# Softmax maxima of the last attention layer: from single full-height products to row-tiled groups of four heads, with three pairs of PSUM banks in rotation

## The chip, the cores and the metric

The kernel runs on the 8 cores of one Trainium2 chip. Each core holds one image of the batch, 256 channels by 1024 positions, from the first layer to the last; the cores exchange nothing. The metric is the device time of the slowest core in microseconds (us). Before the change, three runs gave a median of 346.78 us (346.71, 346.78 and 384.39).

## The reference, cut to what matters

Four attention layers follow each other. The change touches the last alone, which has 8 heads of 32 channels:

```python
tokens = x.reshape(B, C, N).transpose(0, 2, 1)
qkv = (tokens @ w_proj + b_proj).reshape(B, N, NUM_HEADS, 3 * HEAD_DIM)
q, k, v = jnp.split(qkv, 3, axis=-1)
attn = jnp.einsum('bihd,bjhd->bijh', q, k) * SCALE
attn = jax.nn.softmax(attn, axis=2)
res = jnp.einsum('bijh,bjhd->bihd', attn, v).reshape(B, N, NUM_HEADS * HEAD_DIM)
out = res @ w_out + b_out + tokens
```

The softmax subtracts something near the largest score of each query before the exponential. Any value close to that maximum gives the same softmax, since it cancels in the division.

## The kernel before, in words

**Precision.** Factors are kept in two parts, a high one that TensorE takes at its fast rate and a low one that holds the rest. In the last layer, the high parts of queries and keys (`qk3[g][part][0]`) lie with head `hd` on partitions 32·hd to 32·hd+31, four heads to a tensor. DMAs also lay them out as stacks (`stacks`): for each head, 96 rows (high, high and low parts), so that one product over 96 rows is a score in full precision. Row 96 of the query stack holds minus the maximum of that query, and row 96 of the key stack holds ones, so the score comes out with the maximum already taken off.

**Blocks and steps.** The layer is cut into 4 blocks: two groups of 4 heads (`HG`), times two halves of 512 queries. A block has 8 steps (`NT`), one for each tile of 128 keys, so there are 32 steps. A step s consists of

- 4 scores on PE (`score3`, L770), one per head: 128 keys by 512 queries into one bank of PSUM;
- 4 exponentials on ACT (`exp3`, L1036), each from its bank into `probs3`, which has 5 buffers;
- the products with the values (`weigh3`, L781) for the step before, s-1, four heads side by side in `PV_BANK`; they wait for all 4 exponentials of that step;
- in some steps, the denominators (`denominators`, L788): pairs of steps are added up on POOL (L1138), late ones on DVE (L1431, L1439), and a product with ones takes the sum. They fall in steps 4, 6, 8 and so on to 22, then in 26 and 30.

**Maxima.** The maxima of a block must be known before its first score. For block 0 they come from `first_maxima` (L720 on PE, L1394 on DVE): four products of 32 rows each, one per head, on four row groups of the array, from the high parts alone, and two reductions over two banks each. For blocks 1 to 3, `row_max3` makes 96 single products over 96 rows of the stacks (L743), each reduced by DVE alone (L1381), through three banks of their own, 5 to 7. They are spread over the steps, up to 5 in a step at first and 4 later, one behind each score; the last falls in step 19. When a block's maxima are complete, DVE joins the halves (L1387), PE turns them (`turn_max3`, L750), ACT copies and negates them (`copy_rows`, L1019), and SP puts them into row 96 of the stack by DMA (`place_rows`, L414). This happens in step 5 of the block before.

**Banks.** Scores rotate over 3 banks (0, 1, 2) while there are maxima, and over 4 after that. Bank 3 takes the values, bank 4 the denominators.

**Order.** Each engine runs its own list in program order and waits on semaphores. On PE a step is written as score, maximum, score, maximum, ..., then the values of the step before, the denominators if due, and the turning if due. ACT's list in a step is 4 exponentials, then (in step 8) a copy of the output weights (L1065), a rounding of finished heads (L1058) in steps 14, 22 and 29, a copy of the accumulated values out of `PV_BANK` (`copy_heads`, L1042) in steps 8, 16 and 24, and the copy of the turned maxima. The values of step 8, 16 or 24 cannot start before `copy_heads` is done.

Line numbers of rows are those of the kernel before: L438 is the helper for three-part products.

## Time and profile before

| what | value |
|---|---|
| runs | 346.71, 346.78, 384.39 us |
| profiled execution, device time | 347.27 us |
| its span on the slowest core (7) | 345.4 us, granted clock 0.998 |
| spans of the 8 cores | 343.1 to 345.4 us |
| PE busy | 332.0 us (96%), 1883 matmul rows |
| DVE busy | 237.5 us (69%) |
| ACT busy | 169.9 us (49%) |
| POOL busy | 142.2 us (41%) |
| L1381, single maxima on DVE, 96 | 59.4 us, 680 ns each |
| L743, single maxima on PE, 96 | 39.6 us, 419 ns each |
| L770, scores on PE, 128 | 49.0 us, 424 ns each |

The 347.27 us are the device time of the profiled execution; the span runs from its first instruction to its last, 1.9 us less. Times in the rows count from the span's start. A matmul's length is its latency, not its rate: matmuls overlap, so the distance between two starts tells what one costs. A product in plain fp32, as those with the values, shows as two rows, so four heads are eight rows. PEld is the loading of weights. The 32 steps run from about 226 to 331 us of the span.

### The profile page before, as it was taken

Reading aid. Unit: us, or ns where it says so; the run is one execution under the profiler, and the core shown is the slowest. Engines: PE = TensorE matmul, PEld = TensorE weight load, DVE = VectorE, ACT = ScalarE, POOL = GpSimd, SP = SyncE. Lnnn points to the kernel's source line nnn. Section 1 sums busy time; section 2 is a strip of 40 time slices with the busy share of each in tenths; the row PEclk is TensorE's granted clock in tenths of the full one; section 3 lists DMA queues with packets and bytes.
Section 4 is the critical chain, followed back from the end, with each engine's and each line's share of the span. In section 5 each row is a group of like instructions: output and inputs, shape, how many; then the busy total and the mean of one; then the engine's idle time right before and its main releaser. Section 6 shows DMA issues by size and latency. Waiting matters only on the chain.

```text
span 345.4 us, 4860 instructions; the slowest of 8 cores (343.1 to 345.4 us)
## 1 busy us (share of the span) xinstructions
PE 332.0 (96%) x1883; PEld 232.6 (67%) x1883; DVE 237.5 (69%) x364; ACT 169.9 (49%) x313; POOL 142.2 (41%) x97
## 2 busy tenths in 40 slices
PE   8999999999999999998799999999999999999993
PEld 6888887889787878877599767745444454433341
DVE  2666789454956894635975389498777777728972
ACT  1442465310734653334874314566555476678920
POOL 0222556200015563001892625467656776760310
PEclk9999999999999999999999999999999999999999
DMA  6730000000000000000000034578000000000002
GB/s 206 265 87 1 2 0 3 0 0 2 0 2 0 2 2 0 0 2 0 0 2 3 0 99 114 129 174 200 21 0 2 0 1 2 0 4 0 0 32 91
DMA packets 7239, 12.49 MB, mean 36 GB/s; under 512 B 1616, under 2 KB 2832, under 8 KB 7216
## 3 DMA queue, kind: packets, MB, share of 16 engines
q1 hardware_dynamic: 6736, 11.64, 12.2%
q0 software_dynamic: 192, 0.39, 0.5%
q8 instruction: 15, 0.25, 0.3%
q10 hardware_dynamic: 288, 0.15, 0.2%
q14 instruction: 8, 0.07, 0.1%
HBM read 4.80 MB, written 1.05 MB: 17 GB/s over the span
## 4 chain that ended last, share of the span: by engine, by line
PE 80%; DVE 13%; ACT 4%; issue 1%; POOL 0%; ACTq 0%; DVEq 0%
PE banks L438 33%; PE banks L770 10%; PE banks L781 9%; PE banks L743 6%; PE banks L585 5%; PE banks L788 4%; PE banks L658 3%; DVE row_max L1277 2%; DVE full_max L1279 2%; DVE half_max L1381 2%; PE banks L704 2%; DVE turned L1285 2%; ACT probs L929 2%; PE banks L706 1%; DVE bias L1275 1%
## 5 line engine op out<-in xcount | busy, mean ns | idle before, releaser
L1381 DVE TENSOR_REDUCE half_max<-banks 128x1 f32<-128x512 f32 x96 | 59.4, 680 | 20.0 <-PE banks L743 20.0
L438 PE MATMUL banks<-turned,v_hi 128*128 128x512 f32 (+1 forms) x240 | 63.3, 353 | 0.0
L770 PE MATMUL banks<-turned 97*128 97x512 f32 x128 | 49.0, 424 | 0.3 <-ACT h L1036 0.3
L1094 POOL TENSOR_TENSOR rden<-den,neg_one 128x1 f32<-128x1 f32 x24 | 13.0, 540 | 81.6 <-ACT probs L929 81.6
L1096 POOL TENSOR_TENSOR probs<-probs,rden 128x1024 f32<-128x1024 f32 x24 | 45.4, 1894 | 1.9
L438 PEld LDWEIGHTS banks<-turned,v_hi 128*128 128x128 f32 x240 | 41.2, 189 | 5.8 <-issue 0.7
L770 PEld LDWEIGHTS banks<-turned 97*128 97x128 f32 x128 | 23.2, 188 | 28.6 <-issue 13.0
L438 PE MATMUL banks<-turned,v_lo 128*128 128x512 f32 (+1 forms) x120 | 41.7, 348 | 0.0
L929 ACT ACTIVATE probs<-banks,bias 128x1024 f32<-128x1024 f32 x24 | 26.8, 1118 | 29.2 <-DVE bias L1280 25.3
L743 PE MATMUL banks<-turned 96*128 96x512 f32 x96 | 39.6, 419 | 0.5 <-DVE half_max L1381 0.3
L1285 DVE TENSOR_TENSOR turned<-banks,turned 128x512 fp32r<-128x512 f32 x48 | 30.8, 682 | 12.4 <-ACT turned L935 12.4
L935 ACT ACTIVATE turned<-banks 128x512 fp32r<-128x512 f32 x48 | 26.3, 596 | 22.4 <-PE banks L585 22.3
L585 PE MATMUL banks<-ident_mean,probs 128*128 128x128 f32 x192 | 25.7, 275 | 2.3 <-DVE turned L1285 2.3
L585 PEld LDWEIGHTS banks<-ident_mean,probs 128*128 128x128 f32 x192 | 21.6, 140 | 7.3 <-issue 3.6
L438 PE MATMUL banks<-h_hi,u_hi 128*128 128x512 f32 x64 | 25.8, 404 | 0.0
L743 PEld LDWEIGHTS banks<-turned 96*128 96x128 f32 x96 | 18.1, 189 | 10.7 <-DVE half_max L1381 8.0
L438 PE MATMUL banks<-h_hi,u_lo 128*128 128x512 f32 x64 | 25.0, 391 | 0.0
L438 PE MATMUL banks<-h_lo,u_hi 128*128 128x512 f32 x64 | 25.0, 390 | 0.0
L438 PEld LDWEIGHTS banks<-turned,v_lo 128*128 128x128 f32 x120 | 22.7, 189 | 2.9
L1277 DVE TENSOR_REDUCE row_max<-banks 128x1 f32<-128x1024 f32 x16 | 19.5, 1221 | 6.9 <-PE banks L438 6.9
L1295 DVE SCALAR_TENSOR_TENSOR xa<-banks,o_b,xa 128x512 f32<-128x512 f32 (+1 forms) x13 | 9.2, 709 | 20.9 <-PE banks L438 20.9
L1394 DVE TENSOR_REDUCE half_max<-banks 128x2 f32<-128x1024 f32 x16 | 18.5, 1216 | 5.3 <-PE banks L720 5.2
(199 smaller groups left out, 637.5 us busy)
## 6 DMA issues: line engine op xcount, KB each, us to landing
turned<-u_lo SPq DMA_DIRECT2D x24, 64.0 KB, 2.0
turned<-v_lo SPq DMA_DIRECT2D x12, 128.0 KB, 2.3
turned<-v_hi SPq DMA_DIRECT2D x12, 128.0 KB, 2.3
turned<-u_hi SPq DMA_DIRECT2D x18, 64.0 KB, 2.0
xa<-in_x SPq DMA_DIRECT2D x2, 512.0 KB, 6.8
raw<-in_w SPq DMA_DIRECT2D x4, 256.0 KB, 5.4
raw<-in_w SPq DMA_DIRECT2D x2, 512.0 KB, 6.7
out<-xa SPq DMA_DIRECT2D x4, 256.0 KB, 2.7
```

Of the source, the lines that this page charges most:

```text
L438: ins = mm(dst, lhs[i], rhs[j], start=first and n == 0, stop=last and n == 2)
L585: ins = nc.tensor.transpose(turn_bank(half)[:, j, :], probs[:, it % PB, tile(half * TCH + j)], ident)
L743: mm(max_bank(c), stacks[g][0][0:ST, ch, hd, tile(t)], stacks[g][1][0:ST, half, hd, :], start=True, stop=True).then_inc(max3_made, 1)
L770: mm(dst, stacks[g][1][0:ST + 1, jt // TCH, hd, tile(jt % TCH)], stacks[g][0][0:ST + 1, ch, hd, :], start=True, stop=True).then_inc(ring3_ ...
L781: ins = mm(banks[D * hd:D * (hd + 1), PV_BANK, :], v3[:, jt, (n // NCH * HG + hd) * D:(n // NCH * HG + hd + 1) * D], probs3[s % PB3][:, hd ...
L929: run(probs[:, it % PB, :], pair(2 * (it % 2)), ACT.Exp, bias=bias[:, it:it + 1], scale=SCALE_C if l < 2 else 1.0, accum_out=den[:, it:it ...
L935: run(turned_half(0, it, half), turn_bank(half), ACT.Copy).then_inc(turned_hi[l], 1)
L1096: tt(probs[:, it % PB, :], probs[:, it % PB, :], rden[:, it:it + 1].to_broadcast([P, N]), ALU.mult).then_inc(p_done[l], 1)
L1277: link(nc.vector.tensor_reduce(row_max[:, at], pair(2 * (it % 2)), AX_X, ALU.max))
L1285: tt(turned_half(1, it, half), turn_bank(half), turned_half(0, it, half).bitcast(F32), ALU.subtract).then_inc(turned_lo[l], 1)
L1381: nc.vector.tensor_reduce(half_max[:, n % 2, m // NCH, m % NCH:m % NCH + 1], max_bank(c), AX_X, ALU.max).then_inc(max3_done, 1)
L1394: nc.vector.tensor_reduce(of_heads[:, at:at + 2, t], banks[:, first:first + 2, :], AX_X, ALU.max).then_inc(first_done, 1)
```

## The change

What is changed, in the order of the diff:

- The singles are gone. A group (`group_maxima`) is one tile of 128 queries against one half of 512 keys for four heads, made as block 0's are: four products of 32 rows on four row groups, from the high parts, then two DVE reductions over two banks. There are 24 groups for blocks 1 to 3. Group 0 stands between the last projections of the layer; group s+1 stands at the head of step s, up to step 22.
- Three pairs of banks, (0, 1), (4, 5) and (6, 7), rotate. In step s, group s+1 fills the pairs s mod 3 and s+1 mod 3; the scores of heads 0 and 1 take the third pair; the scores of heads 2 and 3 take the pair s mod 3 once DVE has reduced it. Values move to bank 2, denominators to bank 3.
- PE's step is now: group, scores of heads 0 and 1, values of the step before, denominators if due, scores of heads 2 and 3. From step 23 all four scores stand first, in banks 0, 1, 4, 5.
- The turning and the copy of maxima move from step 5 of a block to its step 7, the turning between group and first score, the copy ahead of the step's exponentials. The turned maxima use the bank of that step's second score (bank 6 in step 23).

```diff
-PV_BANK, DEN_BANK, MAX_BANK = 3, 4, 5
-MAX_BANKS = 3
+BLOCK_GROUPS = NCH * TCH
+MAX_GROUPS = (BLK - 1) * BLOCK_GROUPS
+PV_BANK, DEN_BANK, PROJ_BANK = 2, 3, 6
+BANK_PAIRS = ((0, 1), (4, 5), (6, 7))
...
-ROWS_AT = 5
+ROWS_AT = NT - 1
...
-        UNIT_BANKS = (0, 1, 0, 1, 0, 1, 0, 1, 0, 1, 7, 4)
+        UNIT_BANKS = (0, 1, 0, 1, 0, 1, 0, 1, 0, 4, 5, 3)
...
+        def max_pair(group, of):
+
+            return BANK_PAIRS[(group - 1 + of) % len(BANK_PAIRS)]
+
+        def ring_bank(kind, of, hd):
+
+            if kind == "rows":
+                return PROJ_BANK if of == BLK - 1 else ring_bank("score", NT * of - 1, 1)
+            if of + 1 >= MAX_GROUPS:
+                return (0, 1, 4, 5)[hd]
+            return (*BANK_PAIRS[(of + 2) % len(BANK_PAIRS)], *BANK_PAIRS[of % len(BANK_PAIRS)])[hd]
+
+        RING_BANK = [ring_bank(*use) for use in RING]
...
+            def group_maxima(group):
+
+                n, t, half = 1 + group // BLOCK_GROUPS, group % BLOCK_GROUPS // NCH, group % NCH
...
+                if group == 0:
                     pe.wait_ge(first_done, 2 * NCH * TCH)
+                    pe.wait_ge(unit_hi, len(UNITS) - LATE)
+                    pe.wait_ge(unit_full, qk_before(len(UNITS) - LATE))
+                else:
+                    pe.wait_ge(max3_done, 2 * group)
+                    if group == 1:
+                        pe.wait_ge(unit_full, qk_before(len(UNITS) - 1))
+                    else:
+                        pe.wait_ge(ring3_free, ring("score", group - 2, 1)[0] + 1)
+                if group == BLOCK_GROUPS:
+                    pe.wait_ge(unit_hi, len(UNITS))
+                for hd in range(HG):
+                    rows = slice(D * hd, D * (hd + 1))
+                    ins = mm(banks[:, max_pair(group, hd // 2)[hd % 2], :], qk3[g][0][0][rows, tile(ch * TCH + t)], qk3[g][1][0][rows, chunk(half)],
+                             start=True, stop=True)
+                    if hd % 2:
+                        ins.then_inc(max3_made, 1)
...
+                    if STACKS[POOL_STACK] == ("q", g, (ch,)):
+                        pe.wait_ge(pool_stacked, 3 * POOL_HEADS * DMA)
+                    pe.wait_ge(*stack_of("q", g, ch))
+                    for key_chunk in range(NCH):
+                        pe.wait_ge(*stack_of("k", g, key_chunk))
                     pe.wait_ge(ones_placed, g + 1)
                     pe.wait_ge(rows_placed[n], DMA)
                 use, dst = ring("score", s, hd)
                 before = ring_before(use)
                 if before:
                     pe.wait_ge(ring3_free, before)
-                if use == four_from:
-                    pe.wait_ge(max3_done, (BLK - 1) * SINGLES)
+                if hd == 2 and s + 1 < MAX_GROUPS:
+                    pe.wait_ge(max3_done, 2 * (s + 1) + 1)
                 mm(dst, stacks[g][1][0:ST + 1, jt // TCH, hd, tile(jt % TCH)], stacks[g][0][0:ST + 1, ch, hd, :], start=True, stop=True).then_inc(ring3_full, 1)
...
-            for n in range(len(UNITS) - LATE, len(UNITS)):
+            convolve3(len(UNITS) - LATE)
+            group_maxima(0)
+            for n in range(len(UNITS) - LATE + 1, len(UNITS)):
                 convolve3(n)
-            for c in range(maxima_before(0)):
-                row_max3(c)
             for s in range(STEPS3):
                 n, jt = s // NT, s % NT
-                maxima = list(maxima_by(s))
-                for hd in range(HG):
+                ahead = range(2) if s + 1 < MAX_GROUPS else range(HG)
+                if s + 1 < MAX_GROUPS:
+                    group_maxima(s + 1)
+                if jt == ROWS_AT and n + 1 < BLK:
+                    turn_max3(n + 1)
+                for hd in ahead:
                     score3(s, hd)
-                    for c in maxima[hd:hd + 1]:
-                        row_max3(c)
-                for c in maxima[HG:]:
-                    row_max3(c)
                 if s:
                     weigh3(s - 1)
                 for g in sums_at(s):
                     denominators(g)
-                if jt == ROWS_AT and n + 1 < BLK:
-                    turn_max3(n + 1)
+                for hd in range(len(ahead), HG):
+                    score3(s, hd)
...
                 n, jt = s // NT, s % NT
+                if jt == ROWS_AT and n + 1 < BLK:
+                    copy_rows(n + 1)
                 exp3(s)
...
+            def group_maxima(group):
+                n, t, half = 1 + group // BLOCK_GROUPS, group % BLOCK_GROUPS // NCH, group % NCH
+                of_heads = half_max[:, n % 2, :, half].rearrange("p (h t) -> p h t", h=HG)
+                for of in range(2):
+                    dve.wait_ge(max3_made, 2 * group + of + 1)
+                    first = max_pair(group, of)[0]
+                    nc.vector.tensor_reduce(of_heads[:, 2 * of:2 * of + 2, t], banks[:, first:first + 2, :], AX_X, ALU.max).then_inc(max3_done, 1)
+                if group % BLOCK_GROUPS == BLOCK_GROUPS - 1:
+                    dve.wait_ge(max3_done, 2 * (group + 1))
                     join_halves(n)
...
             for s in range(STEPS3):
                 n, jt = s // NT, s % NT
-                maxima = list(maxima_by(s))
+                if s + 1 < MAX_GROUPS:
+                    group_maxima(s + 1)
                 if s % 4 == 0 and s // 4 - 1 in QUADS:
                     carry_pair(s // 4 - 1)
...
-                for c in maxima[0:2]:
-                    row_max3(c)
...
-                for c in maxima[2:]:
-                    row_max3(c)
```

PE, one whole step before the change (step 2). `L770` are scores, `L743` single maxima, `L781` the values of step 1 (whose probabilities are in `probs`); `ring3_free` counts what ACT has taken out of the banks, `max3_done` what DVE has reduced:

```order
L770 MATMUL banks<-turned 128x512 [waits ring3_free]
L743 MATMUL banks<-turned 128x512 [waits max3_done]
L770 MATMUL banks<-turned 128x512 [waits ring3_free]
L743 MATMUL banks<-turned 128x512 [waits max3_done]
L770 MATMUL banks<-turned 128x512 [waits ring3_free]
L743 MATMUL banks<-turned 128x512 [waits max3_done,stacked3]
L770 MATMUL banks<-turned 128x512 [waits ring3_free]
L743 MATMUL banks<-turned 128x512 [waits max3_done] x2
L781 MATMUL banks<-probs,raw 32x512 [waits ring3_free]
L781 MATMUL banks<-probs,raw 32x512 x3
```

PE, the same step after the change. `L734` is the row-tiled group, `L763` a score, `L774` the values:

```order
L734 MATMUL banks<-u_lo,u_hi 128x512 [waits ring3_free,max3_done]
L734 MATMUL banks<-u_lo,u_hi 128x512 x3
L763 MATMUL banks<-turned 128x512 [waits ring3_free] x2
L774 MATMUL banks<-probs,raw 32x512 [waits ring3_free]
L774 MATMUL banks<-probs,raw 32x512 x3
L763 MATMUL banks<-turned 128x512 [waits max3_done,ring3_free]
L763 MATMUL banks<-turned 128x512 [waits ring3_free]
```

Between the second and the third score now stand the values of the step before, and the maxima stand in one group ahead of the first score.

PE after the change, steps 7 and 8, where the maxima of block 1 are turned (`L744`) and the block's first score (`L763` with `rows_placed1`) comes up:

```order
L734 MATMUL banks<-v_lo,v_hi 128x512 [waits unit_hi,ring3_free,max3_done]
L734 MATMUL banks<-v_lo,v_hi 128x512 x3
L744 MATMUL banks<-ident_mean,head_max 16x128 [waits ring3_free,head_max_made]
L763 MATMUL banks<-turned 128x512 [waits ring3_free] x2
L774 MATMUL banks<-probs,raw 32x512 [waits ring3_free]
L774 MATMUL banks<-probs,raw 32x512 x3
L763 MATMUL banks<-turned 128x512 [waits max3_done,ring3_free]
L763 MATMUL banks<-turned 128x512 [waits ring3_free]
L734 MATMUL banks<-v_lo,v_hi 128x512 [waits ring3_free,max3_done]
L734 MATMUL banks<-v_lo,v_hi 128x512 x3
L763 MATMUL banks<-turned 128x512 [waits ones_placed,stacked2,rows_placed1,stacked1,ring3_free,stacked3,pool_stacked]
```

Before, the same turning (`L750`) stood behind the values at the end of step 5, with two whole steps between it and the first score of the next block. Now it stands ahead of the scores of step 7, the last step of the block.

## Rows read from the trace of the kernel before

**Rows 1.** The page's span and its chain that ended last, by engine

```profile
span 345.4 us, 4860 instructions; the slowest of 8 cores (343.1 to 345.4 us)
...
PE 80%; DVE 13%; ACT 4%; issue 1%; POOL 0%; ACTq 0%; DVEq 0%
```

**Rows 2.** Busy time by stretch: steps 0 to 20, then the rest

```profile
core 7: us, PE busy (x) PEld busy (x) DVE busy (x) ACT busy (x) POOL busy (x), PEclk, DMA share, GB/s
226.24:304.28 78.04, 77.54 (x414) 37.22 (x414) 60.80 (x103) 46.71 (x91) 53.17 (x15) 1.00 0.18 42
304.28:332.00 27.72, 27.72 (x163) 10.69 (x161) 21.56 (x11) 24.03 (x48) 7.42 (x5) 1.00 0.01 1
```

**Rows 3.** Timeline of ACT (start, length, engine, line), steps 0 and 21 to 24

```profile
226.24 2.34 ACT L1036 ACTIVATE h<-banks 128x512 f32<-128x512 f32 x4 [0.54 <-PE banks L770]
...
304.28 2.07 ACT L1036 ACTIVATE probs<-banks 128x512 f32<-128x512 f32 x4 [1.48 <-PE banks L770]
...
306.60 2.07 ACT L1036 ACTIVATE raw<-banks 128x512 f32<-128x512 f32 x4
308.52 0.65 ACT L1058 ACTIVATE h_hi<-raw 128x512 fp32r<-128x512 f32 x1
309.58 2.06 ACT L1036 ACTIVATE probs3a<-banks 128x512 f32<-128x512 f32 x4 [0.41 <-PE banks L770]
311.70 2.06 ACT L1036 ACTIVATE probs3b<-banks 128x512 f32<-128x512 f32 x4
```

**Rows 4.** Timeline of PE, values and denominators and what follows them

```profile
235.37 1.06 PE L781 MATMUL banks<-probs,raw 128*32 128x512 f32 x8
236.36 0.50 PE L770 MATMUL banks<-turned 97*128 97x512 f32 x1
236.70 0.40 PE L743 MATMUL banks<-turned 96*128 96x512 f32 x1
...
242.44 1.06 PE L781 MATMUL banks<-probs3a,raw 128*32 128x512 f32 x8
243.32 1.04 PE L788 MATMUL banks<-h,ones 128*32 128x512 f32 x8
244.29 0.50 PE L770 MATMUL banks<-turned 97*128 97x512 f32 x1
```

**Rows 5.** Timeline, the exponential that follows the score at 236.36

```profile
236.90 0.60 ACT L1036 ACTIVATE probs3a<-banks 128x512 f32<-128x512 f32 x1 [1.48 <-PE banks L770]
```

**Rows 6.** Timelines of ACT and PEld: a score and the values after an exponential

```profile
314.10 2.12 ACT L1036 ACTIVATE h<-banks 128x512 f32<-128x512 f32 x4
316.27 0.19 PEld L770 LDWEIGHTS banks<-turned 97*128 97x128 f32 x1 [0.30 <-ACT h L1036]
316.69 0.16 PEld L781 LDWEIGHTS banks<-h,raw 128*32 128x32 f32 x8 [0.24 <-issue]
```

**Rows 7.** Timeline, row-tiled maxima of block 0 on PE and their two-bank reductions

```profile
200.14 4.61 DVE L1394 TENSOR_REDUCE half_max<-banks 128x2 f32<-128x1024 f32 x4
...
205.23 0.39 PE L438 MATMUL banks<-turned,v_lo 128*128 128x512 f32 x1
205.54 0.51 PE L720 MATMUL banks<-u_lo,u_hi 32*128 32x512 f32 x4
205.98 0.50 PE L704 MATMUL banks<-h_hi,w_qkv_hi 128*128 128x512 f32 x1
```

**Rows 8.** Timelines and DMA issues: turned maxima, heads copy, POOL's pair sum, placed rows

```profile
247.73 0.38 PE L750 MATMUL banks<-ident_mean,head_max 128*16 128x128 f32 x2
248.09 4.57 POOL L1138 TENSOR_TENSOR probs3b<-probs3b,h 128x2048 f32<-128x2048 f32 x1 [3.37 <-PE banks L781]
248.15 0.27 ACT L1019 ACTIVATE u_w_lo<-banks 16x128 fp32r<-16x128 f32 x1 [1.16 <-PE banks L750]
...
259.64 0.60 ACT L1042 ACTIVATE probs<-banks 128x512 f32<-128x512 f32 x1 [0.48 <-PE banks L781]
...
turned<-u_w_lo SPq DMA_DIRECT2D x2, 8.0 KB, 2.7
```

More of the change, by code:

```diff
@@ L309, in ring_before @@
             return max((n + 1 for n in range(use) if RING_BANK[n] == RING_BANK[use]), default=0)
-        def maxima_before(s):
-            return min(MAX_FIRST + (STEP_MAX + 1) * s, STEP_MAX * (s + LEAD), (BLK - 1) * SINGLES)
-        def maxima_by(s):
-            return range(maxima_before(s), maxima_before(s + 1))
-        WIDE_FROM = min(s for s in range(STEPS3) if maxima_before(s) == (BLK - 1) * SINGLES) + 1
-        four_from = RING.index(("score", WIDE_FROM, 0))
-        RING_BANK = [n % RING3 if n < four_from else (MAX_BANK, 0, 1, 2)[(n - four_from) % 4] for n in range(len(RING))]
-        def max_bank_number(c):
-            return MAX_BANK + c % MAX_BANKS
-        def max_bank(c):
-            return banks[:, max_bank_number(c), :]
         def row_bank(n):
@@ L334, in proj_bank @@
         def proj_bank(t):
-            return banks[:, MAX_BANK + 1 + t, :]
+            return banks[:, PROJ_BANK + t, :]
         def rows_turned(n):
@@ L722, in first_maxima @@
                         ins.then_inc(first_made, 1)
-            def row_max3(c):
-                n, m = 1 + c // SINGLES, c % SINGLES
-                hd, t, half = m // (NCH * TCH), m // NCH % TCH, m % NCH
+            def group_maxima(group):
+                n, t, half = 1 + group // BLOCK_GROUPS, group % BLOCK_GROUPS // NCH, group % NCH
                 g, ch = n // NCH, n % NCH
-                by_pool = STACKS[POOL_STACK] == ("q", g, (ch,))
-                if m == (POOL_HEADS * NCH * TCH if by_pool else 0):
-                    pe.wait_ge(*stack_of("q", g, ch))
-                if m == 0:
-                    if by_pool:
-                        pe.wait_ge(pool_stacked, 3 * POOL_HEADS * DMA)
-                    for key_chunk in range(NCH):
-                        pe.wait_ge(*stack_of("k", g, key_chunk))
-                if c == 0:
-                    pe.wait_ge(first_done, 2 * NCH * TCH)
-                if max_bank_number(c) == UNIT_BANKS[len(UNITS) - 2] and c < MAX_BANKS:
-                    pe.wait_ge(unit_full, qk_before(len(UNITS) - 1))
-                if c >= MAX_BANKS:
-                    pe.wait_ge(max3_done, c - MAX_BANKS + 1)
-                mm(max_bank(c), stacks[g][0][0:ST, ch, hd, tile(t)], stacks[g][1][0:ST, half, hd, :], start=True, stop=True).then_inc(max3_made, 1)
+                if group == 0:
+                    pe.wait_ge(first_done, 2 * NCH * TCH)
+                    pe.wait_ge(unit_hi, len(UNITS) - LATE)
[14 more added lines that the diff above has]
+                        ins.then_inc(max3_made, 1)
             def turn_max3(n):
@@ L815, in project @@
                 elif t == 0:
-                    pe.wait_ge(max3_done, (BLK - 1) * SINGLES)
+                    pe.wait_ge(max3_done, 2 * MAX_GROUPS)
+                    pe.wait_ge(*rows_copied(BLK - 1))
                 for group in groups:
@@ L1069, in _ @@
                     copy_heads(n - 1)
-                if jt == ROWS_AT and n + 1 < BLK:
-                    copy_rows(n + 1)
         @block.gpsimd
@@ L1460, in _ @@
             join_halves(0)
-            for c in range(maxima_before(0)):
-                row_max3(c)
+            group_maxima(0)
             for s in range(STEPS3):
                 n, jt = s // NT, s % NT
-                maxima = list(maxima_by(s))
+                if s + 1 < MAX_GROUPS:
+                    group_maxima(s + 1)
                 if s % 4 == 0 and s // 4 - 1 in QUADS:
```

20 lines of the change are left out of this document (1 added, 19 removed).

## The prediction, as put on record

> **What bounds the kernel now.** I read the page's chain first: PE holds 80% of the span [rows 1]. Then the busy time by stretch: through steps 0 to 20, 78.04 us, PE is busy 77.54 us while DVE has 60.8 and ACT 46.7; after that PE is still at 27.72 of 27.72, but ACT is now at 24.03 [rows 2]. The granted clock is 1.00 in both. A busy PE is no proof that PE bounds, as matmul lengths are latencies, so I went on to ACT's timeline: the first exponential starts at 226.24, that of step 21 at 304.28, so 21 steps took 3.72 us each, and ACT worked 2.07 us of each [rows 3]. From step 23 on a step can be as short as 2.12 us (309.58 to 311.70), ACT without a gap [rows 3]. So up to step 20 PE's list of eight or nine products, values and denominators sets the pace, and later ACT does. The change takes work from the first part and must not disturb the second.
>
> **What it removes.** 96 single products at a distance of about 0.24 us (236.70 is 0.34 behind 236.36 after a change of shape, later ones less) and 96 reductions on DVE. It adds 24 groups. A group is priced by block 0's: it starts 0.31 us behind the start of the full-height product ahead of it, and the next full-height product starts 0.44 us later; its four products show as one block of 0.51 us, so they run side by side [rows 7]. Four or five singles, 0.95 to 1.2 us, become 0.44 us. By this alone PE would win 96 x 0.24 - 23 x 0.75 = 6 us, where 0.75 is 0.31 + 0.44.
>
> **What it adds: a loop through ACT.** This is the heart of the sum. Before, all four scores of a step stand ahead of the values of the step before, so ACT has four exponentials to do while PE does values and denominators. Now the scores of heads 2 and 3 stand behind the values, and the values wait for the exponentials of heads 2 and 3 of the step before. Nothing overlaps in that circle. I follow it from the start of a third score, t = 0:
>
> - the third exponential starts at 0.54 (236.36 to 236.90 [rows 4, 5]);
> - the fourth follows 0.49 later (four take 2.07, one 0.60: 1.47 / 3) and ends 0.60 after that, at 1.63 [rows 3, 5];
> - the second score of the next step needs the fourth bank: PE's load comes 0.05 after the exponential's end (314.10 + 2.12 = 316.22 against 316.27), at 1.68 [rows 6];
> - the values start 0.42 behind that score (316.27 to 316.69), at 2.10 [rows 6];
> - the next third score starts 0.99 behind the values (235.37 to 236.36), at **3.09**; with denominators 1.85 (242.44 to 244.29), at **3.95** [rows 4].
>
> The group of maxima lies inside the wait: fourth score at 0.34, group at 0.65, PE free at 1.09, first score due before 1.34. DVE's own circle is 0.51 for the group, 0.04 to see it, two reductions at 1.15 of which the last takes 1.22, and 0.05 back: 2.97 [rows 6, 7]. That is under 3.09, so DVE does not bind, by 0.12.
>
> Steps 1 to 22 are 12 without and 10 with denominators: 12 x 3.09 + 10 x 3.95 = **76.6 us**.
>
> **Start.** Group 0 uses DVE while it had nothing to do. I leave the first exponential at 226.24, its score at 225.70; group 1 then stands at 225.26, its first reduction ends 0.51 + 0.04 + 1.22 later, and the first third score starts at 227.1.
>
> **Turned maxima in step 7 of a block.** The turning uses the bank of the second score, so it waits for the fourth exponential at 1.63; PE to ACT takes 0.42 (247.73 to 248.15), the copy 0.27 [rows 8]; the second score comes at 2.42 in place of 1.68: 0.74 us, in steps 7 and 15, **1.5 us**. The placed row lands 2.7 us after its DMA is issued [rows 8], at 2.37 + 0.05 + 2.7 = 5.1; the next block's first score is due when the third bank is free, 1.19 into a step of 3.83, at 5.0. So the landing is just hidden, with nothing to spare. On SP the placing stands behind the stacks as before, which are long laid out by then.
>
> **Copies on ACT.** The copy of the accumulated values (0.60 [rows 8]) stands behind the four exponentials of steps 8 and 16, and the values wait for it: about 0.15 in step 16, and 0.65 in step 8, where the copy of the output weights, which I take as long as the rounding's 0.65 [rows 3], is ahead of it: **0.8 us**. The rounding in steps 14 and 22 delays only exponentials of heads 0 and 1, whose cover is the values; with that cover gone it would cost 0.5 each.
>
> **POOL.** A pair sum of 4.57 us [rows 8] must fit into two steps, 7.0 us; it is due two steps later. Nothing.
>
> **End of the stretch.** 227.1 + 76.6 + 1.5 + 0.8 = 306.0 for the third score of step 22, whose fourth exponential ends at 307.6. Before it ended at 306.60 + 2.07 = 308.7 [rows 3]. So the stretch wins 1.0 us. Then ACT rounds to 308.1 and copies the last turned row to 308.4, and starts step 23 (309.58 before). But that row was placed two steps earlier before; now it lands 2.7 later, at 311.1, and the first exponential of step 24 starts at 311.7, where it started at 311.70 [rows 3]. The win is given back there. The rest is the same list: **no change**. Against the profiled execution's own 347.27 us the sum gives 347.3; the median of the runs is 0.5 below, so 346.8 us.
>
> **A rule against the change.** On DVE a group costs two reductions at 1.15 us [rows 7], 2.3 us in a step, and ACT's 2.07 us in a step stay as they are [rows 3]: each alone is under the step. The Trainium skill, TensorEngine Tiling, section "PSUM Bottleneck", says that tiling makes TensorE faster but not the emptying of PSUM, which may become the bound. By that rule the gain on PE would end at DVE's or ACT's pace, and the step would be 2.97 us; by the row sums it ends in the circle through ACT, at 3.09, close by but for another reason.
>
> **Rivals.** *PE alone sets the pace* (faster). If the exponentials stay off the path, a step is PE's list: 0.34 + 0.31 + 0.44 + 0.34 + 0.42 + 0.99 = 2.84, or 3.70 with denominators: 12 x 2.84 + 10 x 3.70 = 71.1, 5.5 less, so 341.3; with the 2.3 of turning and copies gone too, 339.0. For it: ACT is busy only 60% of a step [rows 2]. Against it: values cannot start before the fourth exponential, whatever PE does. 0.12.
>
> *The group is not side by side* (slower). Place: between fourth and first score. Four products in a row would take 0.34 + 0.24 + 0.24 + 0.31 = 1.13 in place of 0.44; 0.25 of that is free (1.34 - 1.09), so 0.44 x 22 = 9.7 us, 356.5. It costs from 0.69 us per group on, and over 2% from 1.0. Against it: the block of 0.51 [rows 7]. 0.07.
>
> *The granted clock falls* (slower). PE would now stand idle about half a microsecond in each step. If it ran at the lower of its two levels (1.2 in place of 2.4 GHz), the 0.99 of the values alone could double, so 20 us or more, above 366. The rows hold 1.00 also where ACT sets the pace [rows 2]. The Trainium skill, TensorE: Matmul & The Clock Gate, section "A second HAM failure mode: psum-queue depth-cycling", tells of a kernel that cycled banks, idled briefly between groups, and swung between the levels. 0.03.
>
> *The change does less than it says*: the stacks or the last projections hold the first steps back and not the maxima; the start then slips by up to 2 us, 348.8, no change. 0.05.
>
> **How the numbers follow.** The forecast, no change, has 0.73. Its own ends: start to exponential 0.04 shorter and turning and copies free (-0.9, -2.3), the row landing not felt (-1.0), 342.6; start to exponential 0.10 longer (309.58's step has such a start), DVE's 0.12 used up, a row late in each block, 2.2 + 1.4 + 1.5, 351.9. With half of the faster rival inside, the range is **342.0 to 352.5**. Two per cent, about what can be told from no change, is 6.9 us: below 339.9 or above 353.7. Faster by more than that: 0.05 of the first rival and 0.03 of errors in the circle, 0.08. Slower: 0.07, 0.03 and 0.03 for a circle longer by 0.3, 0.13. Within: 0.79.
>
> **What would show it.** Right: step pitch near 3.1 and 4.0 us by turns, the values' weights waiting for ACT, ACT idle ahead of heads 0 and heads 2, DVE idle a little in each step, the fourth exponential of step 22 near 307.6, the start of step 24 late behind step 23. Wrong: a pitch under 3.0 in steps without denominators (faster), or groups longer than 0.7 us, or PE waiting for DVE ahead of groups (slower).

## The result: 1.2% slower, and where it shows

The changed kernel takes 350.98 us (median of four runs, 350.83 to 351.16) against 346.75 us for the one before. The ratio is 1.0116, with a 95% interval of 1.0102 to 1.0131. So it is 4.2 us slower, well outside the spread of its own runs, but under the 2% that I had called a difference. The profiled execution took 351.16 us, the one before 347.27 us [rows 1 is its span]. Some executions, such as the one of 384.39 us before the change, took 6% or more longer because cores of one die ran at a lower clock; the ranges and ratios given below leave them out.

The sum predicted what a step costs. The time is that of the slowest core, so the first view of the changed kernel is that of its cores:

```profile
core 0: 344.4 us, clock 1.000
core 1: 348.7 us, clock 0.979
core 2: 349.4 us, clock 0.979
```

Cores 0, 3, 5 and 6 need 343.1 to 344.4 us, mean 343.75. The same view of the kernel before has 343.1 to 345.4 us, mean 344.7, with a clock of 0.997 or more on every core. Cores 1, 2, 4 and 7 need 348.6 to 349.4 us, mean 348.9, and their mean granted clock is 0.979. So against the kernel before, the changed kernel is 1 us faster on four cores and 4 us slower on the other four, which end 5 us behind the first four. The busy time by stretch shows when, on core 2:

```profile
core 2: us, PE busy (x) PEld busy (x) DVE busy (x) ACT busy (x) POOL busy (x), PEclk, DMA share, GB/s
226.00:228.80 2.80, 1.75 (x9) 0.64 (x9) 2.36 (x2) 2.67 (x6) 2.62 (x3) 1.00 0.44 105
228.80:242.60 13.80, 13.80 (x47) 4.39 (x48) 7.07 (x6) 5.91 (x11) 7.75 (x2) 0.51 0.87 200
242.60:256.00 13.40, 12.78 (x74) 4.20 (x72) 8.68 (x9) 7.86 (x15) 9.12 (x2) 0.99 0.11 24
```

PEclk is 1.00, then 0.51 from 228.8 to 242.6, then 0.99: the lower of TensorE's two levels (1.2 GHz), once, for 13.65 us by the clock's own records, and the full level before and after. Just before the fall, PE was busy for only 1.75 of 2.80 us. (Core 0 shows the same 1.75 from 226.0 to 228.8, and its clock stayed at 1.00.) The timelines of PE, PEld and DVE there (start, length, engine, line, and in brackets the idle time ahead and what ended it):

```profile
226.28 0.73 PE L763 MATMUL banks<-turned 97*128 97x512 f32 x2
226.38 2.36 DVE L1378 TENSOR_REDUCE half_max<-banks 128x2 f32<-128x1024 f32 x2 [1.17 <-PE banks L734]
227.66 0.73 PE L763 MATMUL banks<-turned 97*128 97x512 f32 x2 [0.65 <-DVE half_max L1378]
228.79 0.19 PEld L734 LDWEIGHTS banks<-u_lo,u_hi 32*128 32x128 f32 x4 [0.83 <-DVE half_max L1378]
228.80 0.53 PE L734 MATMUL banks<-u_lo,u_hi 32*128 32x512 f32 x4 [0.40 <-ACT h L1030]
229.25 1.22 PE L763 MATMUL banks<-turned 97*128 97x512 f32 x2
230.40 1.94 PE L774 MATMUL banks<-h,raw 128*32 128x512 f32 x8
```

226.28 to 228.80 is step 0. Its third score waits 0.65 us for the first reduction of group 1 on DVE, and the next group waits 0.40 us for the second one, which ends at 226.38 + 2.36 = 228.74. (PE's row puts that wait down to ACT. But by the code group 2 waits for these reductions and for the second exponential alone, long done by then, and the row of its weights names DVE.) From 229.25 on everything is longer: two scores show 1.22 us where core 0 shows 0.73, values 1.94 where core 0 has 1.06. The circle through ACT is then longer too: the exponentials of heads 2 and 3 start 4.9 us apart in place of 3.1 (ACT's timeline, core 2).

```profile
233.10 1.09 ACT L1030 ACTIVATE probs<-banks 128x512 f32<-128x512 f32 x2 [1.93 <-PE banks L763]
238.00 1.09 ACT L1030 ACTIVATE raw<-banks 128x512 f32<-128x512 f32 x2 [1.93 <-PE banks L763]
...
317.22 2.06 ACT L1030 ACTIVATE probs3b<-banks 128x512 f32<-128x512 f32 x4 [0.70 <-PE banks L763]
```

The last line is step 24's. On core 0 those exponentials start at 311.83; 5.4 us are lost.

### The profile page after: what moved, and what is told of

Same layout as the page of the kernel before. It is cut to its first block, busy times and chain, and to the rows that moved or that the text cites. A ratio compares the mean times of both kernels' runs of the same rounds, so it can differ in the third digit from the quotient of the medians.

```text
span 349.4 us, 4854 instructions; the slowest of 8 cores (343.1 to 349.4 us)
## 1 busy us (share of the span) xinstructions
PE 333.7 (96%) x1883; PEld 220.8 (63%) x1883; DVE 235.5 (67%) x316; ACT 171.0 (49%) x313; POOL 140.8 (40%) x97
## 4 chain that ended last, share of the span: by engine, by line
PE 78%; DVE 13%; ACT 5%; issue 2%; POOL 0%; DVEq 0%
PE banks L430 33%; PE banks L763 13%; PE banks L774 9%; PE banks L577 5%; PE banks L781 3%; PE banks L650 3%; PE banks L734 3%; DVE row_max L1271 2%; DVE full_max L1273 2%; PE banks L696 2%; DVE turned L1279 2%; ACT probs L923 2%; PE banks L698 1%; DVE bias L1269 1%; PE banks L712 1%
## 5 line engine op out<-in xcount | busy, mean ns | idle before, releaser
L1378 DVE TENSOR_REDUCE half_max<-banks 128x2 f32<-128x1024 f32 x48 | 56.6, 1221 | 31.8 <-PE banks L734 31.3
L763 PE MATMUL banks<-turned 97*128 97x512 f32 x128 | 52.5, 482 | 2.3 <-ACT probs3a L1030 1.1
L763 PEld LDWEIGHTS banks<-turned 97*128 97x128 f32 x128 | 22.4, 199 | 45.0 <-issue 15.6
L1391 DVE TENSOR_REDUCE half_max<-banks 128x2 f32<-128x1024 f32 x16 | 18.5, 1217 | 5.3 <-PE banks L712 5.2
L1030 ACT ACTIVATE probs<-banks 128x512 f32<-128x512 f32 x28 | 15.1, 611 | 8.7 <-PE banks L763 8.7
L1030 ACT ACTIVATE h<-banks 128x512 f32<-128x512 f32 x28 | 15.1, 612 | 5.6 <-PE banks L763 5.4
```

Of the source, the lines that this page charges most:

```text
L763: mm(dst, stacks[g][1][0:ST + 1, jt // TCH, hd, tile(jt % TCH)], stacks[g][0][0:ST + 1, ch, hd, :], start=True, stop=True).then_inc(ring3_ ...
L1030: run(probs3[s % PB3][:, hd, :], src, ACT.Exp, scale=SCALE_D).then_inc(ring3_free, 1)
L1378: nc.vector.tensor_reduce(of_heads[:, 2 * of:2 * of + 2, t], banks[:, first:first + 2, :], AX_X, ALU.max).then_inc(max3_done, 1)
L1391: nc.vector.tensor_reduce(of_heads[:, at:at + 2, t], banks[:, first:first + 2, :], AX_X, ALU.max).then_inc(first_done, 1)
```

## What the cores at full clock say of the steps

Core 0 held 1.00 throughout, so its rows measure the terms of the sum. ACT's timeline, exponentials of heads 2 and 3 of steps 0, 2 to 4, 6 to 9 and 22, and the whole step 24:

```profile
228.04 1.09 ACT L1030 ACTIVATE h<-banks 128x512 f32<-128x512 f32 x2 [0.16 <-PE banks L763]
...
234.35 1.08 ACT L1030 ACTIVATE raw<-banks 128x512 f32<-128x512 f32 x2 [0.71 <-PE banks L763]
237.46 1.08 ACT L1030 ACTIVATE probs3a<-banks 128x512 f32<-128x512 f32 x2 [0.83 <-PE banks L763]
241.41 1.08 ACT L1030 ACTIVATE probs3b<-banks 128x512 f32<-128x512 f32 x2 [1.62 <-PE banks L763]
...
248.49 1.08 ACT L1030 ACTIVATE probs<-banks 128x512 f32<-128x512 f32 x2 [1.62 <-PE banks L763]
...
252.42 1.08 ACT L1030 ACTIVATE raw<-banks 128x512 f32<-128x512 f32 x2 [0.69 <-PE banks L763]
...
256.38 1.08 ACT L1030 ACTIVATE probs3a<-banks 128x512 f32<-128x512 f32 x2 [1.55 <-PE banks L763]
...
260.15 1.08 ACT L1030 ACTIVATE probs3b<-banks 128x512 f32<-128x512 f32 x2 [0.70 <-PE banks L763]
...
307.49 1.08 ACT L1030 ACTIVATE raw<-banks 128x512 f32<-128x512 f32 x2 [1.62 <-PE banks L763]
...
311.83 2.06 ACT L1030 ACTIVATE probs3b<-banks 128x512 f32<-128x512 f32 x4 [0.70 <-PE banks L763]
```

Without denominators 234.35 to 237.46 is 3.11 us (3.09 in the sum); with them, to 241.41, 3.95 (3.95). Step 7 with the turning takes 252.42 - 248.49 = 3.93, so the turning adds 0.82 (0.74). Step 9, which carries the delay of the copies, takes 260.15 - 256.38 = 3.77, 0.66 more (0.65). The turning in step 15 cost 0.81, the copy in step 16 delayed step 17 by 0.14 (0.15). From step 0 to 22 the circle took 79.45 us where the sum had 78.9.

DVE shows a little idle time in each step, as forecast: its reductions took 1221 ns each and it waited for the groups on PE.

```profile
L1378 DVE TENSOR_REDUCE half_max<-banks 128x2 f32<-128x1024 f32 x48 | 56.6, 1221 | 26.6 <-PE banks L734 26.0
```

## The experiments

**Two theories for the 4.2 us.** *A, the start:* before, step 0 had five single maxima between its scores, so PE hardly stopped (core 0 shows no wait from 226.70 to 229.69); now it has two waits and little work, the clock falls there, and the rest of the kernel is as forecast. *Its rival, the circle:* the short waits for ACT in every step bring the clock down, and it comes down wherever the cores happen to be. A says that work in step 0 alone mends it. The rival says that it doesn't, and that work in later steps does.

**Work in step 0.** Six products whose results nobody uses, in step 0 alone: four behind the scores of heads 0 and 1, two behind those of heads 2 and 3.

```diff
                 for hd in ahead:
                     score3(s, hd)
+                if s == 0:
+                    pe.wait_ge(rows_done, 1)
+                    fill(4)
...
+                if s == 0:
+                    fill(2)
```

> The changed kernel with six more full-height products, results unused, into the still unused bank of the values in step 0: four behind the scores of heads 0 and 1, two behind those of heads 2 and 3, where PE stood idle for 1.0 and 0.5 us. Theory A (the loss is the granted clock, lowered on some cores because PE has too little work in step 0; cores at clock 1.000 were at 343.1 to 344.4 us against 344.9 before): no core falls below 0.995, all cores end between 343 and 345.5, the slowest gives about 346.5 us, as before the change or 0.3 under it. Rival B (the low work of steps 1 to 3, which have no denominators, lowers the clock): still some cores at 0.98 and 350.5 to 351 us. Rival C (the loss is in the steps themselves and the clock only goes along with it): 351 us or, with the products' own time, more.

Measured: 346.81 us (median of ten, 345.98 to 349.39), ratio to the kernel before 0.9978 (0.9944 to 1.0012). PE's timeline of core 0, step 0:

```profile
225.13 0.72 PE L763 MATMUL banks<-turned 97*128 97x512 f32 x2
225.69 1.08 PE L768 MATMUL banks<-turned 96*128 96x512 f32 x4
226.61 0.62 PE L763 MATMUL banks<-turned 97*128 97x512 f32 x2
227.07 0.64 PE L768 MATMUL banks<-turned 96*128 96x512 f32 x2
227.63 0.50 PE L734 MATMUL banks<-u_lo,u_hi 32*128 32x512 f32 x4
```

No wait is left. Seven of the eight cores span 343.5 to 344.8 us at 0.999 or 1.000, as the undisturbed cores of the changed kernel did. Core 3 spans 347.6 at 0.990, but its fall, 6.83 us long, is elsewhere (columns as above):

```profile
10.00:20.00 10.00, 8.07 (x33) 6.73 (x32) 6.38 (x19) 3.79 (x7) 2.33 (x7) 0.74 0.63 184
```

That is the start of the program, which neither version of step 0 touches. Three of the ten runs had such a core (0.988 or 0.990; 348.9 to 349.4 us), and so had five of the 17 runs of the kernel before that were taken beside them (349.2 to 349.8 us); where theirs lay, no profile shows. The 4.2 us are gone with six products in one step: theory A. The products themselves cost nothing: cores at 0.998 or more have a mean span of 343.9 us with them and without.

**Work in steps 1 to 3 instead.** The changed kernel, with the first score of steps 1 to 3 made three times.

```diff
+                for _ in range(2 if hd == 0 and 0 < s < 4 else 0):
+                    mm(dst, stacks[g][1][0:ST + 1, jt // TCH, hd, tile(jt % TCH)], stacks[g][0][0:ST + 1, ch, hd, :], start=True, stop=True)
```

> The changed kernel with the first score of steps 1, 2 and 3 made three times (two more products in each, six in all), and nothing added in step 0. The circle through ACT leaves room for one such product in a step, the second should cost about 0.24 us in each: 0.7 us. Theory A (step 0 is where the work is missing): the clock still falls on some cores, 351 to 352 us. Rival B (steps 1 to 3): no core falls, 347.0 to 347.5 us.

Measured: 351.49 us (350.57 to 355.87), ratio 1.0111 (1.0081 to 1.014). Not mended. But the falls are shorter: cores 1 and 5 have one of 3.41 us (0.993, spans 346.4 and 346.1), core 3 one of 10.24 us (core 3, columns as above, and a row of its PE timeline):

```profile
228.80:229.20 0.40, 0.15 (x4) 0.15 (x4) 0.20 (x1) 0.40 (x2) 0.40 (x1) 0.85 1.02 220
229.20:229.40 0.20, 0.20 (x4) 0.14 (x4) 0.00 (x0) 0.20 (x1) 0.20 (x1) 0.50 0.74 185
...
229.78 1.22 PE L764 MATMUL banks<-turned 97*128 97x512 f32 x2
```

The fall still begins at the end of step 0's waits, at about 229.1, ahead of the first added product (L764, at 229.78). So the cause is in step 0. What the later work does is to end the longest falls sooner: in seven of the eight runs no core is below 0.984, where every run of the changed kernel has one at 0.979 or 0.980. Why a fall then lasts 3.41 us on two cores and 10.24 on a third stays open. At full clock the added work costs 0.6 us (cores at 0.998 or more have a mean span of 344.5 us, against 343.9 without it), about the 0.7 expected.

**Is there a wait to fill in each step?** On top of the filled step 0, so with the clock out of the way, the first score of each step made twice, and in another kernel the third. The first lies in the wait that the sum left between the group (PE free at 1.09) and the first score (1.34); the third lies on the circle. A rival says that PE's list sets the pace, and then both cost the same. The edit is the one above with another condition (`hd == 2` in the second kernel):

```diff
+                for _ in range(1 if hd == 0 and 0 < s < 23 else 0):
...
```

> With the six products of step 0 as in fill_step0, the score of head 0 is made twice in each of the steps 1 to 22. Theory (the circle third score, exponentials, second score, values, third score sets the pace and the first score has about 0.25 us of slack in it): steps stay at 3.1 and 4.0 us, span within 1 us of that of fill_step0. Rival (PE's list sets the pace): 22 x 0.24 = 5.3 us longer.

> As first_score_twice, but the score of head 2 is made twice in steps 1 to 22 in place of that of head 0: the same number of products. Theory (the circle third score, exponentials, second score, values sets the pace): each lies in the circle, 22 x 0.24 = 5.3 us over fill_step0 in the span of cores at full clock, 349 to 350 us. Rival (PE's list sets the pace): the same as first_score_twice.

Measured, one run each: first score twice 347.0 us, mean span 344.4 (0.5 over the cores at full clock of the kernel with the filled step 0). Third score twice 351.87 us, mean span 349.1. So the same 22 products cost next to nothing ahead of ACT's circle and about 5 us, 0.22 each, on it. PE's timeline of the second, core 1:

```profile
231.16 0.50 PE L764 MATMUL banks<-turned 97*128 97x512 f32 x1
231.51 0.64 PE L765 MATMUL banks<-turned 97*128 97x512 f32 x2
...
234.51 0.50 PE L764 MATMUL banks<-turned 97*128 97x512 f32 x1
```

L764 is the added product, L765 the scores. From 231.16 to 234.51 is 3.35 us, 0.24 more than 3.11. The circle of the prediction is confirmed.

**Does emptying PSUM bind?** The reductions of the maxima read 128 of 512 columns of each bank. This leaves three quarters of the keys out of the maxima of blocks 1 to 3.

```diff
-  nc.vector.tensor_reduce(of_heads[:, 2 * of:2 * of + 2, t], banks[:, first:first + 2, :], ...)
+  nc.vector.tensor_reduce(of_heads[:, 2 * of:2 * of + 2, t], banks[:, first:first + 2, 0:CH // 4], ...)
```

> With the six products of step 0, DVE's reductions of the groups of blocks 1 to 3 read the first 128 of each bank's 512 columns only, so the maxima of these blocks are those of a quarter of the keys. DVE's part of a step shrinks from 2.3 to about 0.8 us. Theory (DVE's circle of 2.97 us does not bind against 3.1): spans within 0.7 us of fill_step0's. Rival (DVE binds, by the rule that emptying PSUM becomes the bound): several us shorter.

```profile
232.06 0.76 DVE L1388 TENSOR_REDUCE half_max<-banks 128x2 f32<-128x256 f32 x2 [2.01 <-PE banks L734]
235.15 0.76 DVE L1388 TENSOR_REDUCE half_max<-banks 128x2 f32<-128x256 f32 x2 [2.34 <-PE banks L734]
```

A pair of reductions now takes 0.76 us, DVE waits over 2 us for each group, and the groups still come 3.09 us apart. The run took 347.48 us, with spans of 343.1 to 345.7 us, mean 344.2. By the Trainium skill, TensorEngine Tiling, section "PSUM Bottleneck", the emptying may become the bound; by these rows it does not in the blocks with a circle through ACT.

**The same gap in the kernel before.** If PE's missing work is the cause, and not the row-tiled products or the new order, the old kernel must show it too. Its five maxima of step 0 go to step 1, which then has ten; nothing else changes.

```diff
+            if s < 3:
+                return range((maxima_before(0), maxima_before(0), maxima_before(2), maxima_before(3))[s], (maxima_before(0), maxima_before(2), maxima_before(3))[s])
             return range(maxima_before(s), maxima_before(s + 1))
```

> The kernel before the change, with the five single maxima of step 0 moved to step 1, so that PE has only the four scores in step 0, with waits between them, and nothing else is touched. Theory (too little work of PE in step 0 lowers the granted clock): on some cores the clock is under 0.995, with a stretch at the lower level that begins within steps 0 to 2, and the slowest core is 3 to 5 us longer than its neighbours. Rival (the clock falls because of the row-tiled products or of the new order of steps): all cores stay at 1.00 and the time is 347 to 348.5 us.

Measured: 349.33 us (348.42 to 352.52), ratio 1.006 (1.002 to 1.01), and a fall on core 7 (columns as above, and a row of its PE timeline):

```profile
226.00:230.00 4.00, 3.47 (x12) 1.78 (x12) 3.00 (x6) 3.47 (x8) 3.81 (x3) 1.00 0.61 145
230.00:234.00 4.00, 3.51 (x9) 1.38 (x8) 4.00 (x7) 1.39 (x3) 1.75 (x1) 1.00 0.90 209
234.00:238.00 4.00, 4.00 (x15) 2.11 (x15) 2.36 (x5) 1.19 (x2) 2.17 (x1) 0.57 0.89 210
...
230.31 3.79 PE L745 MATMUL banks<-turned 96*128 96x512 f32 x7
```

One stretch of 3.41 us, span 347.4; in seven of the eight other runs the slowest core was at 0.984 to 0.995 and spanned 347 to 351 us. So the clock falls with single maxima and in the old order too: neither the row-tiled products nor the new order is needed. But this run does not show that the gap in step 0 did it. Step 0 ends before 229, and the clock held 1.00 until about 234.4. What stands just ahead of the fall is the other half of the edit: the last seven of step 1's ten maxima take 3.79 us at DVE's pace, 0.54 each, where PE needs 0.24 for one. Nor are the 2.0 us all clock: cores at 0.996 or more span 345.5 us on average, against 344.5 before, so 1.0 us comes without any fall. In neither kernel is every core hit.

**Denominators off the circle.** With the clock cured, the circle is what is left to shorten. The denominators stand behind the scores of heads 2 and 3 in place of between values and scores.

```diff
                 if s:
                     weigh3(s - 1)
-                for g in sums_at(s):
-                    denominators(g)
                 for hd in range(len(ahead), HG):
                     score3(s, hd)
...
+                for g in sums_at(s):
+                    denominators(g)
```

> With the six products of step 0, the denominators stand behind the scores of heads 2 and 3 and not ahead of them. By the circle: they leave it, and PE's list becomes the bound of a step that has them: 0.34 + 0.31 + 0.86 + 0.44 + 0.34 + 0.42 + 0.99 = 3.70 in place of 3.97, so 10 x 0.27 = 2.7 us faster than fill_step0, about 343.8 us. Rival (PE's list is the bound already): no change against fill_step0.

Measured: 342.32 us (341.8 to 345.59), ratio 0.9864 (0.9801 to 0.9928). PE's timeline of core 0:

```profile
238.54 1.06 PE L779 MATMUL banks<-probs3a,raw 128*32 128x512 f32 x8
...
240.20 1.06 PE L786 MATMUL banks<-h,ones 128*32 128x512 f32 x8
241.20 0.50 PE L734 MATMUL banks<-u_lo,u_hi 32*128 32x512 f32 x4
...
242.29 1.06 PE L779 MATMUL banks<-probs3b,raw 128*32 128x512 f32 x8
```

L786, the denominators, now lies where PE waited, and the next values start 242.29 - 238.54 = 3.75 us after the last; as PE no longer waits in that step, this is PE's list, 3.70 in the first rival's sum. Steps without denominators keep 3.11. Ten steps with them save 0.2 each, 2 us. The kernel gained 4.5 us in the medians, and 4.1 us in the mean span of the cores at 0.998 or more (343.9 to 339.7). The third exponentials of steps 2 and 22 (ACT's timelines, core 0 of the kernel with the filled step 0, then of this one) show that all 4.1 us lie between these steps, 73.03 us there and 68.91 here:

```profile
233.36 1.08 ACT L1040 ACTIVATE raw<-banks 128x512 f32<-128x512 f32 x2 [0.71 <-PE banks L763]
306.39 1.09 ACT L1040 ACTIVATE raw<-banks 128x512 f32<-128x512 f32 x2 [1.61 <-PE banks L763]
...
233.87 1.08 ACT L1040 ACTIVATE raw<-banks 128x512 f32<-128x512 f32 x2 [0.71 <-PE banks L763]
302.78 1.09 ACT L1040 ACTIVATE raw<-banks 128x512 f32<-128x512 f32 x2 [0.64 <-PE banks L763]
```

Besides the 2.0 us, the two steps with the turning give 0.3 each: that step and the next took 3.93 and 3.96 us in the changed kernel, and take 4.26 and 3.10 here, 0.5 less, of which 0.2 are counted. The delays of the copies in steps 9 and 17 (0.66 and 0.14 us) are gone, as PE's list now takes that time. The last 0.7 us are the denominators of step 22: they now stand behind the exponentials that ended the count, and up to step 24 they cost nothing more (4.35 us from 306.39 to 310.74, and from 302.78 to 307.13).

**The same without the work in step 0.**

> den_behind without the six products of step 0. Theory (the work missing in step 0 lowers the clock, whatever the later order): some cores at 0.98 again and 345.5 to 347.5 us, 4 to 5 us over den_behind's 342.3. Rival (the denominators' old place in the circle took part in the fall): 342 to 343 us, all cores at 0.995 or more in most runs.

Measured: 347.22 us (345.96 to 347.73), ratio 0.9972 (0.994 to 1.0005), 4.9 us more than with it. In the profiled run cores 0 and 2 are at 0.980 with spans of 345.1 and 344.7 us, each for one stretch of 13.65 us; two have stretches of 3.41 and 6.83 us, and four span 338.4 to 339.8 at 1.000. In eleven of the twelve runs the slowest core is at 0.980 or 0.985. Six products are worth more than the whole reordering: theory A again, in a kernel with other steps.

**Denominators in halves.** Two heads in each step in place of four in every second one, to bring every step to the same length.

```diff
-                    denominators(g)
+                    denominators(g, range(HG // 2, HG) if s < MAX_GROUPS else range(HG))
+                for g in sums_at(s + 1) if s + 1 < MAX_GROUPS else ():
+                    denominators(g, range(HG // 2))
```

> As den_behind, but each sum's denominators are split: heads 0 and 1 at the end of the step before, heads 2 and 3 at the end of the step where they were, up to step 22. By PE's list each of the 22 steps then has 0.43 us more than one without denominators: 2.84 + 0.43 = 3.27 in place of 3.11 and 3.75 by turns (3.43 on average), so about 22 x 0.16 = 3.5 us less than den_behind, 339 us. Rival (a split product costs more, since each half needs the array's change of shape of 0.3 to 0.4 us, or waits for POOL's sum half a step earlier): no gain over den_behind, 342 us.

Measured: 350.15 us (349.93 to 350.47, one run 353.28), ratio 1.0079 (1.0046 to 1.0113): a miss, 8 us slower than the kernel that it was made from.

```profile
238.07 1.05 PE L786 MATMUL banks<-h,ones 128*32 128x512 f32 x4
239.05 0.51 PE L734 MATMUL banks<-u_lo,u_hi 32*128 32x512 f32 x4
```

Two heads (x4) take 239.05 - 238.07 = 0.98 us, four heads (x8, 240.20 to 241.20 above) 1.00 us. The four heads lie in four strips of the array and run side by side, so half the heads halve nothing, and each step pays the full price. I had priced the denominators by the product, where the row's price is by the group; the prediction priced the group of maxima rightly and I forgot it here.

**Copies between the exponentials.** The copy of the accumulated values moves between the exponentials of heads 1 and 2 of steps 8 and 16, and that of the output weights from step 8 to the same place in step 9.

```diff
                 for hd in range(HG):
+                    if hd == HG // 2:
+                        between()
```

> den_behind, and ACT copies the accumulated values in steps 8 and 16 between the exponentials of heads 1 and 2, where it waits for the third score, and the output weights in step 9, also there. In the trace of the changed kernel these copies lengthened the step after them by 0.66 and 0.14 us. Theory (they stood in the circle): 0.8 us less than den_behind, 341.5 us. Rival (with the denominators out of the circle PE's list is the bound and hides them): no change, 342.3 us.

```profile
253.47 0.60 ACT L1048 ACTIVATE probs<-banks 128x512 f32<-128x512 f32 x1 [0.28 <-PE banks L779]
253.96 1.08 ACT L1042 ACTIVATE probs3a<-banks 128x512 f32<-128x512 f32 x2
...
257.01 0.63 ACT L1076 ACTIVATE v_w_hi<-out_w 128x512 fp32r<-128x512 f32 x1
```

Both copies now stand ahead of the exponentials of heads 2 and 3. Measured: 342.55 us (341.87 to 342.65), ratio 0.9838 (0.9785 to 0.9892). The mean span is 339.4 us, against 339.9 for the seven cores of the kernel it was made from that held their clock: 0.5 us at the most, and the medians don't show it. The rival holds: the copies that delayed the circle before already fell into what PE's list takes, as the steps of the kernel it was made from show.

**The turning in the bank of the first score.** Not that of the second.

```diff
-                return PROJ_BANK if of == BLK - 1 else ring_bank("score", NT * of - 1, 1)
+                return PROJ_BANK if of == BLK - 1 else ring_bank("score", NT * of - 1, 0)
```

> copies_between, and in steps 7 and 15 the turned maxima use the bank of the first score of the step and not of the second, so that they wait for the third exponential and not the fourth. Theory: ACT's list still puts the copy behind the fourth exponential, so only PE's 0.42 us from turning to copy is taken off, 0.3 to 0.5 us in each of two steps: 0.6 to 1.0 us less than copies_between, about 340.8 us. Rival (the first score now waits for the copy, which gives back what is won): same as copies_between.

Measured: 343.15 us (median of three runs, 342.75 to 345.75), ratio 0.9883 (0.9816 to 0.995), mean span 340.5, about 1 us worse where 0.6 to 1.0 us less was expected. PEld's timeline of core 0:

```profile
248.88 0.30 PEld L763 LDWEIGHTS banks<-turned 97*128 97x128 f32 x2 [0.64 <-ACT u_w_lo L1023]
```

The first score now waits 0.64 us for the copy out of its bank, with the second behind it. In the bank of the second the first score runs during that copy.

So the best two are the kernel with its denominators behind the scores (342.32 us) and the one with the copies moved as well (342.55 us). They can't be told apart by these runs. Both beat the kernel before by 1.4 to 1.6%, and the changed kernel by 8.5 us, and both need the six products in step 0.

## Why the prediction was right and wrong

The forecast was 346.8 us, no change, with a range of 342.0 to 352.5. The time lies in the range and under 2%, but on the slow side, and for a reason that I had given 0.03.

- **The circle through ACT: right.** 3.11 and 3.95 us where I had 3.09 and 3.95; the doubled scores show that it is this circle and not PE's list. The first rival (PE alone) is refuted: 22 products ahead of the circle cost 0.5 us at most.
- **The group of maxima: right.** It takes 0.51 us as a block, the next score starts 0.43 behind it (228.63 to 229.06 on core 0). The second rival is refuted.
- **DVE and the emptying of PSUM: right,** they don't bind. The run with narrow reductions shows that taking over half of DVE's time away changed nothing. A sign that I had listed for being wrong, PE waiting for DVE ahead of a group, does show and costs nothing: on core 0 a group's weights are loaded at 234.54, 0.05 behind the end of DVE's reductions, but the first score behind it, at 235.00, is held by the third exponential anyway (234.35 + 0.60).
- **Start: 0.4 early.** The third score of step 0 came at 227.50, not 227.1, because the first came at 226.11 where I had left it at 225.70. PE shows its 0.65 us wait for DVE there, as forecast; I priced that wait and did not ask what it leaves of PE's work.
- **Turned maxima and copies on ACT: right** within 0.1 each.
- **End: right by two errors.** The third score of step 22 came at 306.94, not 306.0 (0.4 from the start, 0.5 from hundredths in 22 steps and the turning). The placed row was issued at 309.25 and the score that needs it started at 311.22, so it landed within 1.97 us, not the 2.7 of the median [rows 8]. Step 24's exponentials at 311.83, forecast 311.7, are the sum of both. Against the same core before (312.73) this is 0.9 us earlier; I had compared with core 7 [rows 3] alone.
- **The third rival, the granted clock: the step that failed.** That 350.98 us lies in the range is luck: the upper end, 351.9, was made of other terms (DVE's margin used up, late rows, exponentials that start later behind their scores), of which hardly any came. The mechanism was named and then priced as all or nothing: the lower level for the whole stretch, "20 us or more, above 366", so unlikely. What came was one stretch of 13.65 us on four of eight cores, which end 5 us behind the others. And the place was wrong: I looked for it in the half microsecond of each step, which the chip bore at 1.00 through all later steps, and not in step 0, which has no values and no denominators and lost its interleaved maxima. The material for it was in the trace before: what PE does in step 0 without the maxima. I argued "the rows hold 1.00 also where ACT sets the pace" from [rows 2], where PE was at 27.72 of 27.72. That row has no waiting PE in it and could not bear the argument. The Trainium skill, TensorE: Matmul & The Clock Gate, section "A second HAM failure mode: psum-queue depth-cycling", describes brief idling between groups that makes the clock swing; in this kernel the idling in each step did not, and that at the start did, for one stretch.
- **The slowest core.** Even with the right size the chance of it was to be counted over eight cores: each run of the changed kernel had at least one core at 0.979 or 0.980, and the slowest core is the time. That is why its runs agree so well (0.1%), although its four cores at full clock alone would have given 346.2 us: the slowest of them, 344.4, and the 1.8 us that lie around the span (351.16 - 349.4).

**What stays open.** Why a fall begins on some cores and not on others that do the same work, and why it lasts 3.41 us on one and 13.65 on another. How much of the work in step 0 is needed: six products were enough, fewer weren't tried. And whether the old kernel would fall by a gap in step 0 alone, as the one run that tried it also thinned step 1.

## What to carry to other kernels

Whoever makes a stretch of TensorE cheaper should look for the place where its work becomes thinnest (here it was the first step of a pipeline whose other parts had not begun), and read the granted clock there on every core: a gap on one core in one step is the time of the whole kernel. A few products without use can buy it back (six of them, 4.2 us here). When an order puts the consumer of a step between its producers, draw the circle through the other engine, and keep everything off it that may stand elsewhere: here the denominators, whose move gained 4.1 us at full clock.

## What the runs showed of the hardware

- The granted clock is each core's own: in one execution of one program cores 1, 2, 4 and 7 fell to the lower level, and cores 0, 3, 5 and 6, with the same instructions, did not.
- It fell for stretches of 3.41, 6.83, 10.24 and 13.65 us, on different cores and in different kernels, and came back by itself while the list of work went on unchanged.
- Short waits of PE in each of 22 steps (PE busy 12.67 of 13.40 us on core 0 from 242.6 to 256) left the clock at 1.00; step 0 (1.75 of 2.80 us) was followed by a fall on four cores of eight.
- Products in four strips of the array cost the same by the group: two heads 0.98 us, four heads 1.00 us.
